# Two middle biases move from TensorE to VectorE, the scores are spread in full precision, and the orders are new

**Trace summary.** One profiled execution on the slowest core, in us unless ns is written; L12 is line 12 of the kernel. 1 busy time (PEld: TensorE's weight loads), 2 busy tenths in 40 slices (PEclk: granted clock), 3 DMA queues, 4 the chain that ended last, 5 costly groups with the idle time before them and its releaser, 6 DMA issues.

```text
span 1411.6 us, 34650 instructions
## 1 busy us (share of the span) xinstructions
PE 1373.7 (97%) x10900; PEld 1325.3 (94%) x10900; DVE 1168.9 (83%) x3873; ACT 999.3 (71%) x2376; POOL 998.7 (71%) x2005
## 2 busy tenths in 40 slices
PE   4899999999999999999999999999999999999997
PEld 3799999999999999999999999999999999999996
DVE  5788888888888888888888888888888888888874
ACT  3577777777777777777777777777777777777763
POOL 3677777777777777777777777777777777777751
PEclk8999999999999999999999999999999999999999
DMA  7011120110110110110110110121211111111100
GB/s 190 1 42 28 53 52 26 52 52 26 52 52 26 52 52 26 52 52 26 52 52 26 52 52 27 52 52 28 50 52 29 49 52 29 49 52 32 31 20 23
DMA packets 83080, 62.70 MB, mean 44 GB/s; under 512 B 40305, under 2 KB 65521, under 8 KB 83057
## 3 DMA queue, kind: packets, MB, share of 16 engines
q1 hardware_dynamic: 83056, 62.43, 16.2%
HBM read 45.62 MB, written 16.78 MB: 44 GB/s over the span
## 4 chain that ended last, share of the span: by engine, by line
PE 95%; DVE 2%; POOL 1%; ACT 1%; issue 0%; DMA 0%; SPq 0%; DVEq 0%; POOLq 0%; ACTq 0%
PE BANK L366 29%; PE BANK L331 24%; PE BANK L373 15%; PE WIDE L366 8%; PE WIDE L342 8%; PE WIDE L373 4%; PE BANK L358 2%; PE BANK L316 2%; PE BANK L385 2%; DMA W<-in_w1t 0%; PE WIDE L279 0%; DVE BN_A L552 0%; POOL LN_A L730 0%; DVE WLO1W L502 0%; DVE BN_C L552 0%
## 5 line engine op out<-in xcount | busy, mean ns | idle before, releaser
L445 ACT ACTIVATE UHI_B<-BANK 128x512 fp32r<-128x512 f32 x96 | 57.3, 597 | 45.1 <-PE BANK L331 45.1
L445 ACT ACTIVATE UHI_C<-BANK 128x512 fp32r<-128x512 f32 x96 | 57.2, 596 | 42.2 <-PE BANK L331 42.2
L445 ACT ACTIVATE UHI_D<-BANK 128x512 fp32r<-128x512 f32 x96 | 57.2, 596 | 41.0 <-PE BANK L331 41.0
L445 ACT ACTIVATE UHI_A<-BANK 128x512 fp32r<-128x512 f32 x96 | 57.2, 596 | 40.2 <-PE BANK L331 40.2
L593 DVE TENSOR_TENSOR ULO_D<-BANK,UHI_D 128x512 fp32r<-128x512 f32 x96 | 65.9, 686 | 23.1 <-ACT UHI_D L445 22.4
L593 DVE TENSOR_TENSOR ULO_C<-BANK,UHI_C 128x512 fp32r<-128x512 f32 x96 | 65.9, 686 | 17.2 <-ACT UHI_C L445 16.5
L593 DVE TENSOR_TENSOR ULO_A<-BANK,UHI_A 128x512 fp32r<-128x512 f32 x96 | 65.9, 687 | 15.3 <-ACT UHI_A L445 15.0
L593 DVE TENSOR_TENSOR ULO_B<-BANK,UHI_B 128x512 fp32r<-128x512 f32 x96 | 65.8, 686 | 13.6 <-ACT UHI_B L445 12.9
L726 POOL TENSOR_TENSOR LN_D<-MV_D,EPS 128x2 f32<-128x2 f32 x80 | 15.7, 196 | 75.9 <-DVE MV_D L560 75.9
L726 POOL TENSOR_TENSOR LN_A<-MV_A,EPS 128x2 f32<-128x2 f32 x80 | 15.8, 197 | 73.1 <-DVE MV_A L560 73.1
L726 POOL TENSOR_TENSOR LN_B<-MV_B,EPS 128x2 f32<-128x2 f32 x80 | 15.9, 198 | 64.3 <-DVE MV_B L560 64.3
(11 more groups left out here) (508 smaller groups left out, 5920.1 us busy)
## 6 DMA issues: line engine op xcount, KB each, us to landing
X_A<-in_xs SPq DMA_DIRECT2D x16, 256.0 KB, 2.8
X_B<-in_xs SPq DMA_DIRECT2D x16, 256.0 KB, 2.8
X_C<-in_xs SPq DMA_DIRECT2D x16, 256.0 KB, 2.8
X_D<-in_xs SPq DMA_DIRECT2D x16, 256.0 KB, 2.8
out_rows<-O_A SPq DMA_DIRECT2D x16, 256.0 KB, 2.0
out_rows<-O_B SPq DMA_DIRECT2D x16, 256.0 KB, 2.1
out_rows<-O_C SPq DMA_DIRECT2D x16, 256.0 KB, 2.1
out_rows<-O_D SPq DMA_DIRECT2D x16, 256.0 KB, 2.1
```

Of the source, the lines that this page charges most:

```text
L445: nc.scalar.activation(UHI[s][:, 0:J * D], bank(s, step)[:, :], ACT.Copy).then_inc(sem(f"c{step}"), 1)
```

**Starting point.**

| | before |
|---|---|
| time, median of 3 | 1413.41 us |
| lowest, highest | 1413.35, 1413.74 us |
| the profiled execution's own time | 1413.38 us |
| its span | 1411.6 us |
| TensorE products busy | 1373.7 us, 97% |
| TensorE weight loads busy | 1325.3 us, 94% |
| VectorE busy | 1168.9 us, 83% |
| ScalarE busy | 999.3 us, 71% |
| GpSimd busy | 998.7 us, 71% |
| one quarter of a middle pass, from a step of one stream to the same step of the next | 21.15 us |
| a float32 step of TensorE (8 records, as G_D and H_D into BANK), start to next start | 0.88 us |
| relu of 4W or 5W on ScalarE, one | 0.59 us |
| remainder of the scores on VectorE (2L), one | 0.15 us |

**Reference program.**

```python
# x: [128, 128, 256], adj: [128, 128, 128], all float32
h = relu(layernorm(x)); x = x + hypergraph_conv_block(h, adj)       # 0W, 1W: hidden width 512
h = relu(layernorm(x)); x = x + tanh(norm(adj) @ (h @ W) + b)       # 2W
h = relu(layernorm(x)); x = x + attention(h, adj)                   # 3S spreads the scores s, 3W
#   A = s[:, None] + s[None, :];  A = exp(leaky(8 * tanh(A / 8))) * adj;  rows scaled;  A @ h @ w
h = relu(layernorm(x))
y = relu(adj @ (h @ W1) + b1)                                       # 4U, 4W
y = relu(adj @ (y @ W2) + b2)                                       # 5U, 5W
x = x + adj @ (y @ W3) + b3                                         # 6U, 6W
```

**Change tried.** VectorE adds the two biases out of PSUM into H, ahead of a relu that ScalarE now does in place; the bias products, their tables and the split of the scores are gone; the scores are spread by one float32 product for each graph; the five tables of slots are replaced. The diff, cut to its core:

```diff
@@ -18,23 +18,23 @@
 
 PERIOD = 88.0
 PE_SLOTS = {
-    "G": 5.35, "0U": 12.31, "0W": 15.06, "1U": 28.24, "1W": 29.30, "2U": 37.53, "2W": 47.58, "3S": 58.05,
-    "3U": 67.04, "3W": 71.77, "4U": 79.22, "4W": 81.45, "5U": 88.19, "5W": 92.43, "6U": 94.56, "6W": 97.75}
+    "G": 5.03, "0U": 18.28, "0W": 23.04, "1U": 29.55, "1W": 34.98, "2U": 45.66, "2W": 48.39, "3S": 63.29,
+    "3U": 68.21, "3W": 70.61, "4U": 83.87, "4W": 86.20, "5U": 89.28, "5W": 91.09, "6U": 93.96, "6W": 100.54}
 ACT_SLOTS = {
-    "B": 7.76, "G": 9.11, "H0": 19.41, "0U": 20.10, "SH": 27.67, "0W": 29.48, "0Z": 35.13, "1U": 38.55,
-    "1W": 50.06, "2U": 50.52, "2W": 52.65, "2X": 62.96, "3T": 66.43, "R": 66.74, "3E": 70.56, "3U": 74.63,
-    "3W": 85.75, "4U": 88.17, "4W": 94.08, "5U": 95.60, "5W": 104.13, "6U": 105.95}
+    "B": 16.67, "G": 19.56, "H0": 21.83, "0U": 25.84, "SH": 29.49, "0W": 34.82, "0Z": 40.41, "1U": 43.66,
+    "1W": 52.92, "2U": 57.40, "2W": 63.51, "R": 65.32, "2X": 67.45, "3T": 70.03, "3E": 70.47, "3U": 80.86,
+    "3W": 88.95, "4U": 90.50, "4W": 93.81, "5U": 100.32, "5W": 105.80, "6U": 108.95}
 DVE_SLOTS = {
-    "T": 1.35, "X": 1.84, "XA": 3.92, "DA": 7.12, "DB": 7.63, "DC": 8.09, "DD": 16.85,
-    "0U": 19.97, "0W": 24.84, "0S": 27.11, "0A": 27.54, "1U": 32.14, "1W": 36.20, "1S": 38.08, "1A": 40.42,
-    "2U": 47.94, "2W": 50.48, "2S": 51.69, "2A": 52.99, "2N": 56.85, "2H": 56.91, "2L": 59.70, "3L": 66.92,
-    "3R": 68.47, "3E": 68.78, "3U": 72.60, "3I": 73.27, "3J": 74.81, "3W": 75.32, "3S": 75.46, "3A": 78.04,
-    "4U": 88.72, "5U": 93.48, "6U": 100.06, "6W": 107.35}
+    "T": 3.90, "X": 4.63, "XA": 14.25, "DA": 18.63, "DB": 18.99, "DC": 20.57, "DD": 30.10, "0U": 32.13,
+    "0W": 35.26, "0S": 36.47, "0A": 37.90, "1U": 42.66, "1W": 49.42, "1S": 50.94, "1A": 52.77, "2U": 59.47,
+    "2W": 61.69, "2S": 64.38, "2A": 64.62, "2N": 71.31, "3L": 77.37, "3R": 78.92, "3E": 79.04, "3U": 82.01,
+    "3I": 83.33, "3J": 84.12, "3W": 84.15, "3S": 84.54, "3A": 84.64, "4U": 94.08, "4W": 98.78, "5U": 102.44,
+    "5W": 104.12, "6U": 107.62, "6W": 109.61}
 POOL_SLOTS = {
-    "TB": 22.80, "N0": 23.21, "DI": 32.53, "RX": 35.58, "RB": 43.38, "NZ": 46.54, "RH": 50.72, "AT": 51.59, "N1": 53.29,
-    "2A": 68.84, "N2": 70.77, "2S": 75.24, "N3": 94.85, "X3": 99.95}
+    "TB": 4.30, "N0": 4.66, "AT": 18.88, "RX": 19.83, "RB": 26.07, "NZ": 27.29, "RH": 29.33, "DI": 36.07,
+    "N1": 41.34, "2A": 49.38, "N2": 50.94, "2S": 60.59, "N3": 72.68, "X3": 79.13}
 SP_SLOTS = {
-    "F": -62.50, "W": -31.17, "X": -29.19, "D": -22.11, "R": -19.11, "T": 2.34, "O": 88.50}
+    "F": -85.78, "W": -77.52, "X": -70.22, "D": -63.96, "R": -27.02, "T": -4.43, "O": 97.17}
 
 
 def ordered(slots):
@@ -80,14 +80,11 @@
         GAMMA, BETA, ACOL = COLS[:, 0:HC], COLS[:, HC:2 * HC], COLS[:, 2 * HC:]
         B1 = sb("B1", [P, DH])
         B2, L1B, L3B1, L3B2, L3B3 = (sb(n, [P, D]) for n in ("B2", "L1B", "L3B1", "L3B2", "L3B3"))
-
-        BIAS = {step: sb(f"BIAS{step}", [P, J, D], F32R) for step in ("4W", "5W")}
-        SHARES = sb("SHARES", [P, P], F32R)
+        BIAS = {"4W": L3B1, "5W": L3B2}
         BW = sb("BW", [P, D])
         WA = sb("WA", [P, D])
         SPREAD = sb("SPREAD", [P, HC + DC, P])
         IDENT = sb("IDENT", [P, P])
-        IDENTR = sb("IDENTR", [P, P], F32R)
         OFFDIAG = sb("OFFDIAG", [P, P])
         ONES = sb("ONES", [P, P])
         JUNK = sb("JUNK", [P, J, P])
@@ -286,7 +281,8 @@
                 last.then_inc(sem("shift_products"), 1)
 
 
-            FREED = {"G": "cG", "3S": "sums_done", **{step: f"l{step}" for step in U_STEPS}, **{step: f"c{step}" for step in W_STEPS}}
+            FREED = {"G": "cG", "3S": "sums_done", **{step: f"l{step}" for step in U_STEPS}, **{step: f"c{step}" for step in W_STEPS},
+                     "4W": "b4W", "5W": "b5W"}
             FREED_BY = {"c0W": J, "l1U": J, "c1W": J, "c2W": J, "c3W": J}
 
             def bank_free(s, step, k):
@@ -353,9 +349,6 @@
                     pe.wait_ge(sem(f"c{step[0]}U"), c["v"][0] if step == "1W" else c["n1"])
                     bank_free(s, step, k)
                     to = bank(s, step)
-                    biased = step in BIAS
-                    if biased:
-                        nc.tensor.matmul(to[:, :], SHARES[:, :], BIAS[step][:, :, :], start=True, stop=False)
                     for j in range(J):
                         dst = to[:, j, :] if step == "0W" else to[:, j * n:(j + 1) * n]
                         at = [j * chunks * P + m * P for m in range(chunks)]
@@ -364,26 +357,25 @@
                         for w in (lo, hi):
                             for m in range(chunks):
                                 nc.tensor.matmul(dst, UHI[s][:, at[m]:at[m] + P], w[:, m, :],
-                                                 start=(w is lo and m == 0 and not biased), stop=False)
+                                                 start=(w is lo and m == 0), stop=False)
                         if step == "1W":
                             pe.wait_ge(sem("l1U"), c["v"][j])
                         elif j == 0:
                             pe.wait_ge(sem(f"l{step[0]}U"), c["n1"])
                         for m in range(chunks):
                             last = nc.tensor.matmul(dst, ULO[s][:, at[m]:at[m] + P], hi[:, m, :], start=False,
-                                                    stop=(m == chunks - 1 and (j == J - 1 or not biased)))
+                                                    stop=(m == chunks - 1))
                         if step == "0W" or j == J - 1:
                             last.then_inc(sem(f"p{step}"), 1)
                 return f
 
             def spread_scores(s, c, k):
 
-                pe.wait_ge(sem("scores_split"), c["n1"])
+                pe.wait_ge(sem("s_ready"), c["n1"])
                 bank_free(s, "3S", k)
                 for j in range(J):
-                    for part in (SHI, SLO):
-                        last = nc.tensor.matmul(bank(s, "3S")[:, j * P:(j + 1) * P], part[s][:, j:j + 1].to_broadcast([P, P]),
-                                                IDENTR[:, :], start=(part is SHI), stop=(part is SLO))
+                    last = nc.tensor.matmul(bank(s, "3S")[:, j * P:(j + 1) * P], ST[s][:, SC, j:j + 1].to_broadcast([P, P]),
+                                            IDENT[:, :], start=True, stop=True)
                 last.then_inc(sem("p3S"), 1)
 
             parts = {
@@ -395,7 +387,7 @@
                 "5U": unit("5U", H, lambda s, j: T[s][:, j, :], "c4W"),
                 "6U": unit("6U", H, lambda s, j: T[s][:, j, :], "c5W"),
                 **{step: weigh(step) for step in W_STEPS}}
-            run(pe, PE_ORDER, parts, {("A", "0U"): shifts, ("A", "0W"): lambda: pe.wait_ge(sem("shifts_ready"), 1)})
+            run(pe, PE_ORDER, parts, {("A", "0U"): shifts, ("A", "0W"): lambda: pe.wait_ge(sem("w2c_ready"), 1)})
 
         @block.scalar
         def _(act):
@@ -482,8 +474,8 @@
 
             def relu(step):
                 def f(s, c, k):
-                    act.wait_ge(sem(f"p{step}"), c["n1"])
-                    nc.scalar.activation(H[s][:, :, :], bank(s, step)[:, :], ACT.Relu).then_inc(sem(f"c{step}"), 1)
+                    act.wait_ge(sem(f"b{step}"), c["n1"])
+                    nc.scalar.activation(H[s][:, :, :], H[s][:, :, :], ACT.Relu).then_inc(sem(f"c{step}"), 1)
                 return f
 
             parts = {"R": row_sums, "H0": normalise(X, H0, "ln0_ready", "h0_ready"), "B": by_members, "G": take_g, "SH": shift,
@@ -525,20 +517,9 @@
                 for m in range(HC):
                     last = nc.vector.scalar_tensor_tensor(W2[:, m, :], SETUP[:, 1, 0:D], -1.0 / DH, W2G[:, m, :], ALU.mult, ALU.add)
                 last.then_inc(sem("w2c_ready"), 1)
-                nc.vector.tensor_scalar(SHARES[:, :], ONES[:, :], 2 / P, None, ALU.mult).then_inc(sem("shifts_ready"), 1)
 
             def last_weights():
                 low_weights("1W")
-                dve.wait_ge(sem("bias_loaded"), 6 * 16)
-                for step, row in (("4W", L3B1), ("5W", L3B2)):
-                    for j in range(J):
-                        last = nc.vector.tensor_copy(BIAS[step][:, j, :], row[:, :])
-                last.then_inc(sem("bias_high"), 1)
-                dve.wait_ge(sem("bias_high"), 1)
-                for step, row in (("4W", L3B1), ("5W", L3B2)):
-                    for j in range(J):
-                        rest = BIAS[step][P // 2:P, j, :]
-                        nc.vector.tensor_tensor(rest, row[P // 2:P, :], rest.bitcast(F32), ALU.subtract)
                 for step in W_STEPS[2:]:
                     low_weights(step)
 
@@ -625,23 +606,21 @@
                                                    ST[s][:, DINV, j:j + 1], L1B[:, :], ALU.mult, ALU.add)\
                         .then_inc(sem("c2W"), 1)
 
+            def biased(step):
+                def f(s, c, k):
+                    dve.wait_ge(sem(f"p{step}"), c["n1"])
```

(19 more changed lines are left out.)

**Outcome.** New time over old: 0.9952, so close to no change.

| | before | after |
|---|---|---|
| time, median (lowest to highest) | 1413.72 us (1413.35 to 1415.0) | 1407.05 us (1405.21 to 1409.16) |
| ratio | | 0.9952, 95% interval 0.9941 to 0.9964 |
| the profiled execution's own time, its span | 1413.38, 1411.6 us | 1408.94, 1407.1 us |

The account below looks back on a forecast made before the run. TensorE was taken to bound the kernel: 1413.4 us less 29.4 for the bias products, less 1 for the spread of the scores, plus 2 given back in the first and last pass, makes 1385 us, range 1378 to 1397 us.

Parts of the forecast that it names:

- TensorE bounds the loop: Steady loop: TensorE busy every microsecond, VectorE 85%; what leaves TensorE's queue shortens the time, additions elsewhere cost only if TensorE waits.
- The bias products at 0.23 us each, 29.4 us: Ahead of each 4W and 5W: 128 bias products leave TensorE, 0.22 us each to the next product; 29.4 us off.
- The spread of the scores: TensorE's four products, 0.48 us, become two full-precision ones, 0.44 us: 2.6 us saved at best, 1 us in the sum.
- VectorE keeps up: Loop: VectorE gains 88 us of additions, loses 56 us, near 90% busy; no TensorE wait expected ahead of 5U and 6U.
- The rival: VectorE at 90% runs late; TensorE waits 0.3 us before each of 128 steps 5U and 6U, 38 us: 1422 us; slower 0.04.
- The first and the last pass: Last pass has nothing to fill longer turn-rounds, reordered first pass may idle more: 1 to 3 us given back.
- The sum of 1385 us: Whole kernel: 1413.4 - 29.4 - 1 + 2 = 1385 us, range 1378 to 1397 us.

**Why the prediction was wrong.**

**What sank it: VectorE's loop no longer fitted where its code is kept.** The forecast expected that the work added to VectorE would never make TensorE wait in the loop; that was the step that failed, by a cause that it did not consider. In the changed kernel VectorE does nothing for 2.2 us after each jump back to the top of its loop, while 5 blocks of code (8 KB each) are fetched in every pass, where the kernel before fetched none. The loop has 309 instructions in both, but taking the bias tables out of the first pass moved its start by 29 instructions, over the edge of one more block. TensorE waits 0.55 us for the scores and 0.79 us for a bank behind it, loses about 1.9 us a pass from start to start (26 us over the 14 jumps), and behind three of them its clock also fell to the lower level (some 5.5 us). Putting 52 idle instructions ahead of the loop, and changing nothing else, removed the fetches, the gap and the waits: 1372.7 us in place of 1407.1 us. 118 such instructions brought the fetches and the gap back: 1399.2 us. So 34 us of gain went into this, and none of it into a lack of VectorE time.

**TensorE bounds the loop, and products taken from it shorten the time: right.** With the fetches gone TensorE is busy for all of 620 us, and a pass is 81.8 us against 84.6 us.

**The bias products at 0.23 us each, 29.4 us: right in kind, too small.** Putting them back alone, with no fetches in either kernel, cost 36.1 us, 0.28 us each. The distance from a bias product to the next product in the old order missed two things: in the new order it is 0.32 us, and 4W and 5W together are 0.50 us longer with their bias products; and the products of 2W and 3W ran at 117 ns instead of 113 to 114 ns while the bias products were there.

**The spread of the scores, at best 2.6 us and 1 us in the sum: too small in the trace.** It fell from 0.48 to 0.36 us, where 0.44 us was forecast: 64 x 0.12 = 7.7 us. With the new orders it came to 5.1 us in the measured time (the kernel with the bias products put back against the kernel before).

**VectorE keeps up, with no wait ahead of 5U and 6U in the loop: right, but its load was mis-sized.** Without the fetches it worked 93% of the loop where 90% was forecast, and TensorE never waited there. The rival, a fixed order running late for lack of VectorE time (1422 us), falls. The forecast added 32 us to VectorE's busy time, 88 us of additions less 56 us of casts and remainders; without the fetches 72 us came. The 0.73 us of a cast were mostly not the cast's own: each ended 0.02 to 0.04 us after an addition of GpSimd beside it, and with the casts gone the first score product of each set, beside such an addition in the new order, takes some 1.4 us instead of 0.42 us. TensorE did not wait for it in the loop.

**The first and the last pass, 1 to 3 us given back: right in kind, somewhat too small.** With four streams no longer there to fill the time, TensorE waits 1.45 us ahead of each 5U and 6U of the last stream, before 0.69 us. Outside the 14 passes between the first jump and the last, the kernel without the fetches took 225.6 us of its span and the kernel before 226.8 us, 1.2 us less, where two passes inside became 5.6 us shorter: some 4.4 us given back. With the fetches it took 229.5 us.

**Taken together.** The sum of 1385 us had two errors of opposite sign. The change without the fetches takes 1372.7 us, 12 us less than forecast and 5 us below the range of 1378 to 1397 us, and the fetches add 34 us. A fetch of code was not among the rivals. The Trainium skill, page "Runtime: NRT & Kernel Launch", section "Instruction fetch mechanics", states that most engines hold 512 instructions (TensorE 2048), that an engine reads ahead in sequence, and that a jump to a place no longer held waits for a fetch. The traces agree: 309 instructions over three blocks of 128, one read ahead, are four blocks, 512 instructions, and stay; over four blocks they don't, and 5 packets come each pass. The same section of the Trainium skill puts the block at 256 instructions, 16 KiB; here a packet is 8 KB, and the gap is there with no idle instructions and with 118 more but not with 52, which blocks of 256 can't explain, so the measurement decides.

**Why the same fault cost more here than it would have before.** With its loop shifted by 86 instructions, the kernel before also fetches in each pass, and its gap is 3.1 us, yet it loses only 14.9 us in all, 1.04 us a pass. Unshifted, its VectorE waits 1.2 us for ScalarE in the steps behind the jump, time that the gap can use, and TensorE waits only 0.36 us a pass by the trace (0.62 us from start to start of 4W in the pass looked at). In the new order, by its timelines, the scores and a bank that TensorE needs come right behind the jump, and TensorE loses 1.9 us. No run moved the jump within one order to test this.

**What to carry to other kernels.**

Where a kernel keeps its passes in a loop, look in the profile for time that an engine loses to "issue" once a turn, and at the packets of the instruction queue in the middle of the run: a few each turn mean that the loop's code is not kept. Count the instructions of the turn and where it starts, since an edit outside of the loop can move it over the edge of a block; some idle instructions ahead of it are then worth more than a retuned order. Compare two orders only when both loops lie in the same way, or the layout of the code is compared with them.

**What the runs showed that was not expected.**

- VectorE's code is fetched in blocks of 8 KB, 128 instructions. A turn of 309 ran with no fetch when it lay over three blocks and with 5 fetches when it lay over four. The gap at the jump was 2.2 to 2.5 us in one order and 3.1 us in another, with a second one of 0.53 to 0.81 us some 2 us later in the changed kernel.
- Some VectorE instructions that read only SBUF are long beside an addition of GpSimd: casts of 128x2 took 0.73 us and ended 0.02 to 0.04 us after it, and score products of 128x256 took some 1.4 us beside one and 0.42 us away from it.
- Short waits can lower TensorE's clock at full load: three of the 14 jumps of the changed kernel, with waits of 0.55 to 0.63 and 1.04 to 1.06 us close together, were followed by a granted clock of 0.57 to 0.85 over 4 us, and cost some 1.8 us each. A fourth such pair (0.55 and 1.06 us at 496 us) was not, nor was any of the 14 jumps with waits of 0.53 to 0.82 and 0.17 us in the kernel shifted by 118.
- A product of one float32 step for the spread of the scores, in four records, runs at 0.09 us a record, faster than the 0.11 us of the other float32 steps.
- ScalarE's relu of 128x512 takes 632 ns from and to SBUF, 591 to 593 ns from PSUM.
